# Second batch prepared around the first maximum pass, and q's transfers on a second queue

### What does this kernel compute?

```python
x = x + layernorm(attention(layernorm(x)))       # 16 heads of 16, rotary q and k,
                                                 # k, v = (x @ w_down) @ wk_up, wv_up; causal by pages of 64
x = x + layernorm(ffn(layernorm(x)))
# ffn: h = silu(x@w1.T*s1) * (x@w2.T*s2); h = gelu(h@h1.T*sh1); h = gelu(h@h2.T*sh2); h@w3.T*s3
```

### What was edited?

Batch 0: GpSimd takes the deviation of x before it copies the constant rows, and that of the second batch's x after them. ScalarE's queue issues the 16 q transfers in the first two steps, SyncE's the 16 of k. Batch 1: its x is turned and its latents are made in the first step before the maximum pass of batch 0, its k and q are projected and rotated right after that pass (k in banks 4 and 5, q in 0 and 1), and only v's projection and the spreading are left for step `(0, None, 1)`. Batch 0's x2 is turned after the maximum pass of batch 1 and not before it. Three weight chunks are requested after k's transfers and no longer before them, and are checked later. The full steps keep their order. The core of the diff:

```diff
...
+        def qk_bank(b, which):
...
+            return ((4, 0) if isinstance(b, int) and b == 1 else (2, 4))[which]
...
         def max_bank(u, pair, f):
...
-            def spread(b):
-                for n in range(4):
+            def spread(b, f):
+                for n in range(4 if f is not None else 2):
                     if n == 0:
...
                 load_x(1)
-                for c in in_chain:
-                    load_chunk(c + SLOTS)
...
             def head(a, f, p, fast):
...
                 if p is not None:
-                    spread(p)
+                    spread(p, f)
+                if f is None and a is None:
+                    for c in in_chain:
+                        load_chunk(c + SLOTS)
                 if f is None and a is not None:
...
             def head(a, f, p, fast):
-                if p is not None:
+                if f is None and a is None:
+                    inverse_deviation(0, 0)
+                    set_rows()
+                    inverse_deviation(0, 1)
+                elif f is not None and p is not None:
                     inverse_deviation(0, p)
...
+            def set_rows():
+                pool.wait_ge(const_in, 2 * HG * 16)
+                for c, rows in enumerate((q32, k32)):
+                    for g in range(NG):
+                        nc.gpsimd.tensor_copy(rows[:, g, :], consts[:, c, :]).then_inc(rows_set, 1)
...
             nc.gpsimd.memset(hid_b[:, 0, :], 0.0).then_inc(rows_clear, 1)
...
             nc.gpsimd.memset(v_sb[:], 1.0).then_inc(pool_const, 1)
-            pool.wait_ge(const_in, 2 * HG * 16)
-            for c, rows in enumerate((q32, k32)):
-                for g in range(NG):
-                    nc.gpsimd.tensor_copy(rows[:, g, :], consts[:, c, :]).then_inc(rows_set, 1)
             pool.wait_ge(pool_const, 2)
...
                 nc.scalar.copy(x1o[:], x1n[:]).then_inc(x1_kept, 1)
...
+            def spread_q(b):
+                act.wait_ge(rows_set, 8)
+                if later(b):
+                    act.wait_ge(av_done, STEPS * b)
+                for n in range(2):
+                    act.wait_ge(rotated, 4 * b + n + 3)
+                    for d in range(D // 2):
+                        act.dma_start(q32[n * D // 2 + d::QUAD, :, :],
+                                      rot[d * H:(d + 1) * H, n + 2, :]).then_inc(moved[n + 2], 16)
...
             def convert(c):
...
             def evac_x2T(b, fast):
...
                 if not later(b):
-                    nc.scalar.copy(tmp[:], ps[:, 6:8, :]).then_inc(x2T_sb, 1)
+                    nc.scalar.copy(tmp[:], ps[:, 0:2, :]).then_inc(x2T_sb, 1)
                 elif fast:
...
                             high(f, m, gated, gates[m % 3], hid_a, 1.0, high1)
-                    if p is not None and m == 3:
+                    if p is not None and m == 3 and (f is not None or a is None):
                         evac_xT(p)
-                    if p is not None and m == 5:
+                    if p is not None and m == 5 and (f is not None or a is None):
                         evac_lat(p)
+                if p is not None and f is None and a is not None:
+                    spread_q(p)
                 if a is not None:
...
                 if f is None and a is None:
-                    for c in range(in_chain[0], in_max0[0] + SLOTS):
+                    for c in in_chain:
+                        convert(c)
+                    spread_q(0)
+                    evac_xT(1)
+                    evac_lat(1)
+                    for c in in_max0:
                         convert(c)
...
             def tail(a, f, p, fast):
                 def before_tile(m):
-                    if a is not None and m == KF - 2:
+                    if f is not None and a is not None and m == KF - 2:
                         evac_x2T(a, fast)
...
                             high(f, m, gelu3_done, tmp[:, m % 2, :], hid_a, OUT_SCALE, high3)
+                if f is None and a is not None:
+                    evac_x2T(a, fast)
+                if p is not None and f is None:
+                    evac_mT(p, 1)
                 if p is not None:
                     exp_pair(p, 0, f)
+                if p is not None and f is not None:
                     evac_mT(p, 1)
+                if p is not None:
                     exp_pair(p, 1, f)
...
                     nc.vector.tensor_copy(og[:], ps[:, 4, :]).then_inc(o_sb, 1)
-                    if p is not None and g == 0:
+                    if p is not None and later(b) and g == 0:
                         norm_x(p)
...
             def rotate(b, n):
...
-                bank = (2, 4)[n // 2]
+                bank = qk_bank(b, n // 2)
                 if n == 0 and not later(b):
...
                     heads_out(a, p)
-                if f is None and a is None:
-                    for c in in_chain:
-                        check_chunk(c)
                 if f is not None:
...
                         taken(f, fast, 0, m)
-                if p is not None:
+                turns = p is not None and (f is not None or a is None)
+                if turns:
                     rotate(p, 0)
...
                     attn_stats(a)
-                if p is not None:
+                if turns:
                     rotate(p, 2)
...
                     taken(f, fast, 1, m)
-                    if p is not None and m == 0:
+                    if turns and m == 0:
                         rotate(p, 3)
...
                         norm_x1(a)
-                if f is None and a is not None:
+                if f is None and a is None:
+                    norm_x(1)
+                    for c in in_chain:
+                        check_chunk(c)
+                elif f is None:
                     for c in in_chain1:
...
                         check_chunk(in_max0[m // 2])
+                if f is None and a is None:
+                    for n in range(4):
+                        rotate(1, n)
                 if f is None and a is not None:
...
-            def project_kv(b, f):
+            def project_v(b, f):
                 if f is not None:
...
                 last.then_inc(v_ps, 1)
...
+            def project_k(b, f):
                 if f is not None:
...
                 for odd in range(2):
-                    last = nc.tensor.matmul(ps[:, 2 + odd, :], wk_sb[:, odd * P:(odd + 1) * P], latT[:],
+                    last = nc.tensor.matmul(ps[:, qk_bank(b, 0) + odd, :], wk_sb[:, odd * P:(odd + 1) * P], latT[:],
                                             start=True, stop=True)
...
             def project_q(b):
...
                     for k in range(KE):
-                        last = nc.tensor.matmul(ps[:, 4 + odd, :], wq_sb[:, k, odd * P:(odd + 1) * P], xnT[:, k, :],
-                                                start=(k == 0), stop=(k == KE - 1))
+                        last = nc.tensor.matmul(ps[:, qk_bank(b, 1) + odd, :], wq_sb[:, k, odd * P:(odd + 1) * P],
+                                                xnT[:, k, :], start=(k == 0), stop=(k == KE - 1))
                 last.then_inc(qk_ps, 1)
...
             def scores(b, u, f_before=None):
...
                         pe.wait_ge(gelu3_done, 8 * (f_before + 1))
+                    elif later(b):
+                        pe.wait_ge(x2T_sb, 1)
+                    else:
+                        pe.wait_ge(terms, 16)
                 else:
...
             def turn_x2(b):
                 pe.wait_ge(xn2_ready, TT * (b + 1))
-                transposes(on, 6).then_inc(x2T_ps, 1)
+                if not later(b):
+                    pe.wait_ge(mx_used, 32 * (b + 2) - 1)
+                transposes(on, 6 if later(b) else 0).then_inc(x2T_ps, 1)
...
             def max_scores(b, u, f):
...
                         pe.wait_ge(moved[part], MOVES * (b + 1))
+                    if not later(b):
+                        pe.wait_ge(lat_sb, 2)
                 for pair in range(2):
...
                     gated_in(a, f, p, fast)
+                elif a is not None:
+                    attention_end(a, 0)
+                    attention_end(a, 1)
                 else:
-                    if a is not None:
-                        attention_end(a, 0)
-                        attention_end(a, 1)
-                    if p is not None:
-                        turn_x(p, a)
-                        latents(p)
-                if a is not None:
-                    turn_attn(a, p)
-                if p is not None:
-                    project_kv(p, f)
+                    turn_x(0, None)
+                    latents(0)
+                if a is not None:
+                    turn_attn(a, p if f is not None else None)
+                if p is not None:
+                    project_v(p, f)
+                    if f is not None or a is None:
+                        project_k(p, f)
                 elif f is not None:
...
                 if p is not None:
```

(36 more changed lines are left out.)

### What did one profiled run look like?

One profiled execution on the slowest core, in us unless ns is written; L12 is line 12 of the kernel. 1 busy time (PEld: TensorE's weight loads), 2 busy tenths in 40 slices (PEclk: granted clock), 3 DMA queues, 4 the chain that ended last, 5 costly groups with the idle time before them and its releaser, 6 DMA issues.

```text
span 2367.6 us, 36486 instructions
## 1 busy us (share of the span) xinstructions
PE 2240.9 (95%) x13600; PEld 1042.4 (44%) x13600; DVE 1466.5 (62%) x2901; ACT 1008.8 (43%) x1499; POOL 76.8 (3%) x80
## 2 busy tenths in 40 slices
PE   2859999999999999999999999999999999999988
PEld 1334444444444444444444444444444444444444
DVE  2556666757666675766657576666757666574543
ACT  2433426353443535344253534425353443535432
POOL 1000000000000000000000000000000000000000
PEclk7676999999999999999999999999999999999999
DMA  3120000000000000000000000000000000000000
GB/s 128 64 89 28 19 10 27 11 28 19 28 19 10 27 11 28 19 28 19 10 24 14 28 19 28 19 10 25 13 28 19 28 19 2 30 16 19 1 9 11
DMA packets 43342, 58.20 MB, mean 25 GB/s; under 512 B 4144, under 2 KB 32176, under 8 KB 43184
## 3 DMA queue, kind: packets, MB, share of 16 engines
q1 hardware_dynamic: 43184, 55.80, 6.9%
HBM read 30.10 MB, written 8.39 MB: 16 GB/s over the span
## 4 chain that ended last, share of the span: by engine, by line
PE 82%; issue 8%; DVE 6%; ACT 2%; SPq 1%; POOL 0%; DMA 0%; DVEq 0%; POOLq 0%; ACTq 0%
PE ps L867 43%; PE ps L815 11%; PE ps L953 8%; PE ps L826 8%; DVE mx L654 4%; PE ps L930 2%; PE ps L790 2%; PE ps L752 2%; PE ps L836 2%; PE ps L769 1%; PE ps L777 1%; PE ps L783 1%; SPq L243 1%; ACT xnT L338 1%; ACT hid_a L407 0%
## 5 line engine op out<-in xcount | busy, mean ns | idle before, releaser
L654 DVE TENSOR_REDUCE mx<-ps 128x2 f32<-128x256 f32 (+3 forms) x512 | 401.4, 822 | 168.1 <-PE ps L953 159.3
L867 PE MATMUL ps<-hid_b,h_sb 128*128 128x512 f16 x2048 | 481.2, 380 | 0.0
L428 ACT ACTIVATE tmp<-ps,s_sb 128x512 f32<-128x512 f32 x256 | 176.0, 687 | 713.4 <-PE ps L867 709.0
L867 PE MATMUL ps<-hid_a,h_sb 128*128 128x512 f16 x2048 | 447.7, 379 | 1.7 <-DVE tmp L573 1.6
L375 ACT ACTIVATE hid_b<-ps 128x1024 f32<-128x1024 f32 (+3 forms) x512 | 327.7, 706 | 202.8 <-PE ps L815 197.8
L867 PEld LDWEIGHTS ps<-hid_b,h_sb 128*128 128x128 f16 x2048 | 182.0, 98 | 287.3 <-issue 64.0
L867 PEld LDWEIGHTS ps<-hid_a,h_sb 128*128 128x128 f16 x2048 | 199.9, 98 | 245.8 <-issue 10.9
L953 PE MATMUL ps<-k,q 20*128 20x128 f32 (+3 forms) x2048 | 262.8, 518 | 39.8 <-DMA q<-rot 25.0
L815 PE MATMUL ps<-q,k 21*128 21x512 f32 (+3 forms) x2048 | 280.3, 496 | 9.9 <-DVE mx L654 5.1
L867 PE MATMUL ps<-turned,w_sb 128*128 128x512 f16 x1024 | 236.2, 382 | 7.5 <-DVE tmp L573 7.5
L826 PE MATMUL ps<-hid_b,v_sb 128*17 128x512 f32 (+3 forms) x2048 | 198.9, 461 | 10.1 <-issue 7.3
(11 more groups left out here) (95 smaller groups left out, 1788.3 us busy)
## 6 DMA issues: line engine op xcount, KB each, us to landing
xt<-in_x SPq DMA_DIRECT2D x16, 512.0 KB, 3.9
hid_a<-in_h SPq DMA_DIRECT2D x16, 512.0 KB, 3.8
k<-rot SPq DMA_DIRECT2D x256, 32.0 KB
q<-rot SPq DMA_DIRECT2D x256, 32.0 KB
x1n<-in_x SPq DMA_DIRECT2D x16, 512.0 KB, 3.8
out<-tmp SPq DMA_DIRECT2D x16, 512.0 KB, 3.0
hid_a<-in_w SPq DMA_DIRECT2D x6, 512.0 KB, 5.3
q<-mt SPq DMA_DIRECT2D x32, 16.0 KB
```

The source lines that it names most:

```text
L428: nc.scalar.activation(tmp[:, m % 2, :], ps[:, m % banks, :], ACT.Gelu, scale=s_sb[:, n, m:m + 1]).then_inc(done, 1)
L654: nc.vector.tensor_reduce(negmax[g // 2][:, 2 * pair:2 * pair + 2, g % 2, t], ps[:, max_bank(u, pair, f):max_bank(u, pair, f) + 2, 0:n], A ...
L867: last = nc.tensor.matmul(out_, lhs, rhs, start=(k == 0 and n == 0), stop=(k == src.shape[1] - 1 and n == len(pairs) - 1), skip_group_chec ...
```

### What were the times without the change?

| what | value |
|---|---|
| median of 3 runs | 2366.8 us (2363.19 to 2373.81) |
| profiled execution | 2369.55 us, span 2367.6 us |
| TensorE matmul busy | 2240.9 us, 95% |
| VectorE busy | 1466.5 us, 62% |
| ScalarE busy | 1008.8 us, 43% |
| GpSimd busy | 76.8 us, 3% |
| mean granted clock of TensorE | 0.96 |
| TensorE busy from 60 to 80 us (first maximum pass) | 18.87 of 20 us, clock 0.50 |
| TensorE busy from 100 to 120 us (first attention pass) | 18.18 of 20 us, clock 0.83 |
| TensorE busy from 160 to 180 us | 3.46 of 20 us, clock 0.51 |

### What was predicted before the run?

The prediction took transfer issues, not arithmetic, to bound the first 210 us, and TensorE the steady loop. Net 12.7 us from the first batch and 12.7 from the second gave 25 us, 2342 us; range 2332 to 2355 us.

### What happened to the run time?

New time over old: 0.9909, so faster.

The changed kernel takes 2343.8 us (median of 4, 2340.93 to 2353.6) against 2365.0 us before (4 runs, 2359.44 to 2373.81): 0.9909 of it, interval 0.9883 to 0.9935, so 21 us less. The profiled execution took 2353.6 us, span 2351.7 us; TensorE is busy for 2245.4 us (2240.9 before) at a mean granted clock of 0.962 (0.960). The change lies in the first 200 us.

The account below looks back on a forecast made before the run.

Parts of the forecast that it names:

- Every microsecond taken from the first 210 us reaches the end.: Whole kernel: the steady loop keeps TensorE busy and is left alone, so time saved in the first 210 us shortens the total.
- 8.0 us come back from the deviation,: First batch: VectorE waited 9.07 us for the deviation behind GpSimd's row copies; about 1.0 is the operation, 8.0 us return.
- With both queues issuing, q is out about 11 us after the projection; the maxima start after 16.3, so 8.7 us come back.: First batch, q projection to maxima: 11 us of issuing plus 5.3 us of copies and latents, against 25.0 before; 8.7 us return.
- The projections of k and q cost 5.4 us, 1.4 come back.: After the first maxima: second batch's k and q projections delay scores 5.4 us; the maxima's earlier turn returns about 1.4.
- The second reductions start 36.7 us after the attention's end, set by the weight checks.: Second batch: attention ends near 130, six weight checks near 166.7; VectorE's reductions start there, 12.7 us earlier than before.
- x2's turn: no change.: Second batch: x2's turn adds 1.94 us of TensorE where it formerly waited for the maxima's copy, so no change.

### Why the prediction came out as it did

The forecast was 2342 us, a gain of 25 us in two equal parts, 12.7 us for each of the first two batches; measured were 2343.8 us and 21 us. The main cause of the gain is the order of the work in the first two steps, not the second queue. With the second queue taken away the kernel took 2336.2 us, 0.9875 of the kernel before (0.9849 to 0.9901), and with it 0.9909 (0.9883 to 0.9935). Those intervals overlap, so that the second queue costs time is not shown by the times alone, but the trace shows where it costs 4.7 us. Most of the gain is in three pieces: the deviation ahead of GpSimd's row copies (5.9 us of the first step), the weight checks behind VectorE's rotations (5.5 us of the first), and x and latents of the second batch made early (7.8 us of the second). A kernel with these three and no more took 2339.0 us, 26 us below the kernel before beside it; the first attention, 4.5 us shorter in its trace, makes up most of the rest. The deviation was also tried alone, 8.4 us in the times; the checks and the latents were not, and their shares are read from traces.

- **"Every microsecond taken from the first 210 us reaches the end."** It held in the times. At the second attention's start the changed kernel was 18.0 us ahead, and the medians are 21 us apart; with the deviation alone it was 5.8 and 8.4 us, with the three pieces 23.0 and 26 us, with the whole change on one queue 23.9 and 27 us. In the one profiled execution of the changed kernel only 11.5 us were left at the first store, because TensorE stayed at the 0.50 clock until about 223 us, 32 us into that attention; in the kernel before it was 13 us, with one queue 9 us. Filling TensorE's wait ahead of it lifted the clock there to 0.90 and changed nothing in the times (2344.2 us). What decides when the clock rises stays open.
- **"8.0 us come back from the deviation,"** which GpSimd had taken behind its row copies. It was applied 7.9 us earlier. About 2 us were lost again, 1.8 of them because v's projection, now so early, ran at half the rate (3.78 us for 1.99). With this part alone the first maxima started 5.9 us earlier and the time fell by 8.4 us, 2363.6 to 2355.3 us. The Trainium skill, "TensorE: Matmul & The Clock Gate", section "What's actually happening", calls the throttled state the default, which activity releases. That the slow projection was this state is not shown: the granted clock in the profile's rows is 1.00 from 15 to 20 us. What the rows do show is that 3.78 us is also what k's projection, with as many columns, took at a granted clock of 0.50 to 0.53 (from 74.82 us on).
- **"With both queues issuing, q is out about 11 us after the projection; the maxima start after 16.3, so 8.7 us come back."** This step failed. The issue of the last q transfer ended 13.6 us after q's projection, and the maxima started 21.1 us after it (26.57 to 47.66), against 25.0 before, so 3.9 us came back. The forecast let each queue issue at the pace of one alone, 0.56 us a transfer. Together they needed 0.64 and 0.69 us (10.28 and 10.98 us for 16), and q landed 7.8 us after its last issue had begun, as 512 KB weight loads had been requested ahead of it; with those held back it was 2.6 us, and the maxima started 19.3 us after the projection. With one queue the first maxima started 1.9 us earlier, with v's projection equally fast in both. What did come back here was another thing, which the forecast had left out: three weight checks no longer stand before the first rotation on VectorE. The rotation started at 23.00 in place of 28.98, 6.0 us earlier, in two kernels whose q projections start within 0.1 us of each other.
- **"The projections of k and q cost 5.4 us, 1.4 come back."** This was sized too low. They took 7.8 us (74.82 to 82.6 us), mostly at the low clock; from the first maxima to the first scores it is 35.0 us in place of 28.9. So the first batch brought 3.5 us at its scores, not the 12.7 of the forecast. And the early projections buy nothing: with them back in the second step the kernel took 2334.7 us, with them early 2336.2 us, both on one queue.
- **Not forecast: the first attention**, from its first scores to its last product, took 39.0 us in place of 44.2, at a mean granted clock of 0.82 in place of 0.74. How much of this the change brings is open. In the six traces with x and latents of the second batch made early it took 37.5 to 42.3 us, in the two without 44.1 and 44.2; among the six the clock was between 0.70 and 0.91, with the shortest attention at the highest.
- **"The second reductions start 36.7 us after the attention's end, set by the weight checks."** Right in mechanism, 39.0 us measured, 49.1 before, so 10.1 us came back and not 12.7. ScalarE issued for 10.8 us, not 9, and that held the attention output's copy for 4.1 us after its input was there; without it the same stretch took 34.3 us. With one queue and only x and latents of the second batch made early it took 39.7 us: their 7.6 us of turn, copy, latents and copy (134.6 to 142.2 us in the kernel before) are what leaves the path.
- **"x2's turn: no change."** About 1 us in the traces.

The sum came out near the measured one partly by luck. At the second attention's start the lead was 18.0 us, not 25: 3.5 us from the first batch and 10.1 from the second, plus 5.2 of the first attention, which the forecast had left alone, less 0.8 in the second maximum pass. The checks behind the rotations, some 6 us that were not booked, are in those 3.5 us; without them the first batch would by an estimate have brought nothing. The second queue, booked as a gain, cost 1.9 us at the first maxima and 4.7 us in the second step. The Trainium skill, "DMA: Bandwidth & Descriptors", section "Issuing engines are not separate DMA queues", says that transfers from different engines end on the same 16 DMA engines and interleave, and that only the sequencer's issue time is saved. The traces agree, and here not even all of that is saved: 0.56 us a transfer alone, up to 0.69 with both.

### What carries over to other kernels?

Before a second queue is booked as a gain, ask what its engine has to do next: 11 us of issuing on ScalarE held a copy on the critical path for 4 us after its input was there, and the reductions behind it came 4.7 us later. Look in each engine's own order for work that nobody waits for and that stands before work on the path; moving GpSimd's row copies and VectorE's weight checks back gave 5.9 and 5.5 us at the first maxima. Moving work across a wait pays only if it goes where its engine was idle: latents made while q was in flight were free, k's and q's projections before the scores were not.

### What did the hardware show?

- Two engines issuing 32 KB transfers between on-chip tiles at once slowed each other, from 9.2 to 10.3 us for the sixteen of k and from 9.0 to 11.0 us for the sixteen of q.
- Those transfers landed 2.6 us after the last issue had begun on quiet queues, and 7.8 us after it when 512 KB loads had been requested about 3 us ahead of the last of them.
- TensorE was busy for 17 to 19 of 20 us in the maximum passes and kept the 0.50 clock through them (160 to 200 us), also when the clock had been at 0.90 just before. The rise to 1.00 came 8 to 32 us after the second attention's start, in different executions.
